# Contracting the carried-in values over a whole tile, and issuing the two heads of a pair alternately

## The edit

The carried-in matmul contracts over all the rows of the tile in which the last window of the chunk before lies (128, or 96 where that tile has 96 tokens), and reads those rows of `V` and of `band_past`, rather than the 32 rows of that window alone. And the order of the matmuls in a pair of heads is turned round: before, all of the first head and then all of the second; after, both heads' carried-in matmuls, then for each tile both heads' matmuls.

```diff
                     def values(v, pair):
 
                         m, gv = divmod(v, GROUPS)
-                        for hh in range(2):
+
+                        def head(hh):
+
                             h = 2 * pair + hh
                             feat = (GH * gv + h) * DH
-                            rows_out = slice(DH * hh, DH * (hh + 1))
-                            if has_past(m):
-                                j = TL[m - 1] - 1
-                                q = WIN * ((WINS[m - 1] - 1) % WPT)
-                                mm(p_heads[rows_out, pair, 0:WIN], V[q:q + WIN, (m - 1) % 3, j, feat:feat + DH],
-                                   band_past[q:q + WIN, h, :], start=True, stop=False, skip_group_check=True)
-                            for j in range(TL[m]):
-
-                                wide = min(SPAN, TOK[m] - P * j)
-                                last = mm(p_heads[rows_out, pair, P * j:P * j + wide], V[:, m % 3, j, feat:feat + DH],
+                            return h, slice(feat, feat + DH), slice(DH * hh, DH * (hh + 1))
+
+                        if has_past(m):
+                            j = TL[m - 1] - 1
+                            keys = rows_in(m - 1, j)
+                            for hh in range(2):
+                                h, feats, rows_out = head(hh)
+                                mm(p_heads[rows_out, pair, 0:WIN], V[0:keys, (m - 1) % 3, j, feats],
+                                   band_past[0:keys, h, :], start=True, stop=False, skip_group_check=True)
+                        for j in range(TL[m]):
+                            wide = min(SPAN, TOK[m] - P * j)
+                            for hh in range(2):
+                                h, feats, rows_out = head(hh)
+                                last = mm(p_heads[rows_out, pair, P * j:P * j + wide], V[:, m % 3, j, feats],
                                           band[:, j, h, 0:wide], start=(j == 0 and not has_past(m)),
                                           stop=(j == TL[m] - 1), skip_group_check=True)
                         return last
```

## The program it belongs to

```python
def look(t):                      # the window before, then the window itself
    p = jnp.pad(t, ((0, 0), (0, 0), (1, 0), (0, 0), (0, 0)))
    return jnp.concatenate([p[:, :, :nw], p[:, :, 1:]], axis=3)
bk2, bv2 = (look(bk), look(bv))
...
sim = jnp.where(mask, -jnp.finfo(sim.dtype).max, sim)
attn = jax.nn.softmax(sim, -1)
out = jnp.einsum('bhwij,bhwje->bhwie', attn, bv2)     # HEADS = 16, DIM_HEAD = 64, WINDOW = 32
...
for i in range(DEPTH):            # DEPTH = 6
    x = attn_layer(shift_tokens(x), ...) + x
    x = ffn_layer(shift_tokens(x), ...) + x
```

## Baseline

| | |
|---|---|
| time, median of 2 runs | 1347.41 us (1347.16 to 1347.65) |
| the profiled execution: time, span of the slowest core | 1356.68 us, 1354.9 us |
| spans of the eight cores | 1333.1 to 1354.9 us |
| mean granted TensorE clock of the cores | 0.832 to 0.866 |
| TensorE matmul / weight load busy | 1153.0 us (85%) / 857.1 us (63%) |
| VectorE / ScalarE / GpSimd busy | 964.8 us (71%) / 846.0 us (62%) / 497.1 us (37%) |
| line 486, matmul over the tiles of keys | 1344 records, 205.7 us busy, mean 340 ns |
| idle time before line 486 | 21.2 us, 15.3 us of it until ScalarE's line 777 |
| chain of waits | TensorE 54%, VectorE 20%, ScalarE 15%, issue 8% |

### One profiled run, no edit

One profiled execution on the slowest core, in us unless ns is written; L12 is line 12 of the kernel. 1 busy time (PEld: TensorE's weight loads), 2 busy tenths in 40 slices (PEclk: granted clock), 3 DMA queues, 4 the chain that ended last, 5 costly groups with the idle time before them and its releaser, 6 DMA issues.

```text
span 1354.9 us, 29546 instructions; the slowest of 8 cores (1333.1 to 1354.9 us)
## 1 busy us (share of the span) xinstructions
PE 1153.0 (85%) x10970; PEld 857.1 (63%) x11042; DVE 964.8 (71%) x2122; ACT 846.0 (62%) x1912; POOL 497.1 (37%) x463
## 2 busy tenths in 40 slices
PE   3688988999998899999866688989888889899896
PEld 2566666667666676777643556666666666676674
DVE  2887797787788789678624586686866876957762
ACT  2566586685675776668532366576666766756653
POOL 5443343443334435334300243343432443433320
PEclk9898898987787988788878678887977997968776
DMA  7200210210110021021100120210210210200000
GB/s 216 60 12 1 56 41 1 55 41 1 45 41 11 2 58 38 2 56 41 63 1 1 36 60 1 56 41 1 56 41 2 56 41 29 67 2 5 13 1 6
DMA packets 65469, 46.04 MB, mean 34 GB/s; under 512 B 52016, under 2 KB 53808, under 8 KB 65072
## 3 DMA queue, kind: packets, MB, share of 16 engines
q1 hardware_dynamic: 65328, 44.15, 13.0%
HBM read 37.67 MB, written 0.18 MB: 28 GB/s over the span
## 4 chain that ended last, share of the span: by engine, by line
PE 54%; DVE 20%; ACT 15%; issue 8%; DMA 1%; DVEq 0%; SPq 0%; POOL 0%; ACTq 0%; POOLq 0%
PE psum L486 12%; PE psum L391 6%; PE psum L571 5%; PE psum L453 4%; PE psum L503 4%; DVE q_terms L1039 4%; PE psum L456 4%; PE psum L481 4%; PE psum L454 3%; ACT band L777 3%; ACT band L769 3%; PE psum L401 3%; PE psum L601 3%; DVE newton L944 2%; ACT L829 2%
## 5 line engine op out<-in xcount | busy, mean ns | idle before, releaser
L486 PE MATMUL psum<-band,V 128*64 128x128 f32 (+2 forms) x1344 | 205.7, 340 | 21.2 <-ACT band L777 15.3
L503 PE MATMUL psum<-khat,q_rotated 128*32 128x256 f32 x2608 | 188.6, 425 | 24.0 <-issue 16.7
L1305 POOL TENSOR_TENSOR probs<-probs,inv_sum 128x512 f32<-128x512 f32 (+1 forms) x96 | 89.8, 935 | 305.6 <-DVE inv_sum L1009 305.6
L1312 POOL TENSOR_TENSOR k_rotated<-k_terms 128x512 f32<-128x512 f32 (+2 forms) x96 | 106.8, 1113 | 190.6 <-DVE k_terms L1039 190.1
L791 ACT ACTIVATE khat<-k_normed 32x512 f32<-32x512 f32 (+2 forms) x192 | 107.8, 562 | 91.7 <-DVE k_normed L1052 89.4
L1318 POOL TENSOR_TENSOR q_rotated<-q_terms 128x512 f32<-128x512 f32 (+2 forms) x96 | 107.4, 1118 | 153.7 <-DVE q_terms L1039 153.7
L486 PEld LDWEIGHTS psum<-band,V 128*64 128x64 f32 x1344 | 133.1, 160 | 41.7 <-ACT band L777 20.4
L391 PEld LDWEIGHTS psum<-inv_rows,row_sel 128*128 128x128 f32 x768 | 101.1, 203 | 86.6 <-DVE inv_rows L947 81.2
L391 PE MATMUL psum<-inv_rows,row_sel 128*128 128x64 f32 (+1 forms) x768 | 109.8, 289 | 52.7 <-DVE inv_rows L947 52.6
L1039 DVE SCALAR_TENSOR_TENSOR k_terms<-psum,vecs,rotary 128x512 f32<-128x512 f32 (+2 forms) x192 | 118.4, 658 | 42.7 <-ACT squares L797 42.7
L453 PE MATMUL psum<-xs,wqk_split 128*128 128x256 f32 (+2 forms) x384 | 134.6, 350 | 14.6 <-ACT xs L735 12.7
(11 more groups left out here) (128 smaller groups left out, 2268.8 us busy)
## 6 DMA issues: line engine op xcount, KB each, us to landing
wqk<-w_qk_dram SPq DMA_DIRECT2D x48, 256.0 KB, 5.7
wv<-w_v_dram SPq DMA_DIRECT2D x12, 512.0 KB, 6.8
wo<-w_o_dram SPq DMA_DIRECT2D x12, 512.0 KB, 4.4
khat<-khat SPq DMA_DIRECT2D x48, 128.0 KB, 2.5
rotary<-rot_dram SPq DMA_DIRECT2D x2, 2048.0 KB, 11.8
w<-w_dram SPq DMA_DIRECT2D x12, 341.0 KB, 4.7
w<-w_dram SPq DMA_DIRECT2D x12, 192.0 KB, 3.3
V<-mask_dram SPq DMA_DIRECT2D x1, 768.0 KB, 6.1
```

Source lines behind the costliest of these rows:

```text
L486: last = mm(p_heads[rows_out, pair, P * j:P * j + wide], V[:, m % 3, j, feat:feat + DH], band[:, j, h, 0:wide], start=(j == 0 and not has_ ...
L503: last = mm(bank[WIN * q:WIN * (q + 1), j * width:(j + 1) * width], qr[:, ab, WIN * w:WIN * (w + 1)], khat[:, gv, ab, :, WIN * w:WIN * (w ...
L1312: tt(k_rotated[:, :, 0:t], k_terms[:, 0::2, 0:t], k_terms[:, 1::2, 0:t], ALU.add).then_inc(k_rot, 1)
```

## Timing with the edit

The kernel now needs 5.9% less time.

The kernel after is faster: 0.941 of the time of the kernel before, with a 95% interval of 0.937 to 0.945. On 1347.41 us that is 1268 us (1262 to 1274), 79 us less. The forecast was 1301 us and 46 us less; the range began at 1272.

What follows compares the result with a forecast made beforehand. The prediction took TensorE as the bound, matmuls busy 85% of the span and 54% of the chain of waits. Savings of 30 + 13 + 3 = 46 us gave 1301 us, between 1272 and 1330.

Steps and rivals of the forecast that it cites:

- The long calls come from the 32-row matmul between the heads: TensorE, calls with carried-in values: a 32-row matmul stops neighbouring heads overlapping, adding 2.5 us to a first-stack call.
- Alternation adds little, 0.1 us in each of 48 calls: TensorE, the other 48 calls: alternating heads may give 0.1 us each, 5 us, half of it counted.
- A call gets 2.1 us shorter in the first stack and 1.3 us in the second: Calls with carried-in values, 24 per stack: to 1.9 and 1.0 us, so 50 and 32 us off.
- The sum of 87 us: TensorE's time saved in all: 50 us first stack, 32 us second stack, 5 us alternation.
- 60% of the first stack's part and 40% of the second's reach the end: Share of TensorE's saving that shortens the kernel, as VectorE and ScalarE take over: 30 and 13 us.
- A lower clock under denser work might take a little back: Granted clock, whole kernel: denser work could lower it slightly; with heads soon off the path, only 15 us left, 1332 us.

## Looking back

### Why the direction was right and the size too small

In what follows a call is the work of `heads` for one group of four heads; there are 24 calls with carried-in values in each stack. The main cause of the measured outcome: before, every head with carried-in values began with a matmul over 32 rows, so that TensorE changed between 32-row and 128-row matmuls eight times in a call of four heads, and at each change the overlap of neighbouring heads ended. Such a call took 3.51 us in the first stack and 2.43 us in the second at full clock; after the change 1.43 and 0.89 us. That is 24 x 2.08 + 24 x 1.54 = 87 us of TensorE's time, and nearly all of it arrived: the kernel takes 0.941 (0.937 to 0.945) of its time, 79 us less. With the calls stretched to 3.53 and 2.53 us again, by repeating the new 128-row matmul and without any 32-row one, the kernel took 1.005 of the time before.

Point by point:

- **The long calls come from the 32-row matmul between the heads.** Right. With the whole tile alone, in the old order, the ratio was 0.943. The forecast's reading, that heads overlap where all contract over 128 rows, is what the rows show: two heads' eight records take 0.64 us without a change between them, and one head's four take 0.63 us between two changes. The Trainium skill, in "TensorEngine Tiling (Array Packing)", section "Key Properties", says that changing the tiling mode drains the engine and that different tiles can execute in parallel; by these two numbers this trace agrees with both, as the overlap is there within a group and ends at the changes.
- **Alternation adds little, 0.1 us in each of 48 calls.** It added less once the whole tile is there: calls without carried-in values went from 1.22 to 1.20 us and from 1.15 to 1.09 us, under 2 us in sum where 5 were allowed; the whole tile with and without alternation, 0.941 and 0.943, can't be told apart. But the two halves of the change are not additive. Alternation alone, with 32 rows, gave a ratio of 0.954 already, as it puts the two carried-in matmuls of a pair side by side and leaves both heads in one group: a call took 1.82 us in the first stack, four fifths of the way.
- **A call gets 2.1 us shorter in the first stack and 1.3 us in the second.** The first was met (2.08 us), in part by luck: the rows that it was worked out from stood at a granted clock of 0.81, which made the call 3.98 us rather than 3.51 and the one without carried-in values 1.46 us rather than 1.22, while the carried-in records were put at 60 ns each and cost 29 ns ((1.43 - 1.20)/8). The second was somewhat low (1.54 us). The sum of 87 us, 5 of them for alternation, was met as well, by 87 us without it.
- **60% of the first stack's part and 40% of the second's reach the end.** This is the step that failed. By the mean of the cores the first stack got 46 us shorter (695.1 to 649.5 us, for 50 us of shorter calls) and the second 35 us (598.8 to 564.2 us, for 37 us): 91% and 94%. These shares set spans at the granted clock against calls at full clock. With every call taken as it ran, at full or at half clock, the carried-in calls of a core fell from 180 to 75 us in sum, and the 80 us by which the mean span fell are 76% of that (75% and 78% by stack), still far above the forecast's shares. The shares had been guessed from VectorE's 71% and ScalarE's 62% busy time, over the whole span, and cut down from a chain of waits that said more: four fifths of the two lines' busy time lay on it.
- **A lower clock under denser work might take a little back.** Wrong in sign. TensorE spent 311 us at half clock in an undisturbed profile of the kernel before and 241 us after, in the two stacks, on average over the cores. What a microsecond at half clock costs was fitted over the stacks of eight profiles, eight cores each, with one length for each kernel: 0.31 us in the first stack and 0.32 us in the second, with residuals of 1.1 and 1.3 us. The 71 us less are thus worth an estimated 22 us. This leaves 58 us of the 87, two thirds, as what the shorter calls give at the same clock: 74% in the first stack and 57% in the second. The forecast's shares were somewhat too low even there; by this fit the larger part of the miss, 22 of some 34 us, was the clock. It is a fit over cores and profiles; no run held the clock fixed.

The repeated matmuls brought the time at half clock back to 302 us without any 32-row one, so it doesn't need those. But it isn't set by the length of the calls alone: with alternation alone, over 32 rows, the calls were only 18 us longer in sum than after the full change ((1.82 - 1.43) x 24 + (1.27 - 0.89) x 24), and the time at half clock was 286 us rather than 241; in three of its four runs (in the fourth, cores 0 to 3 had a far lower clock) the mean clock was 0.880 to 0.883, against 0.892 to 0.902 in 11 of 12 after the full change. With all four 32-row matmuls of a call together, and calls only 7 us longer in sum, it was 229 us. What sets the time at half clock stays open. The number of half-clock stretches hardly moved (43 on a core before, 41 after); they got shorter, from 7.6 to 6.1 us on average. They begin where TensorE stands more than usual: in the 2 us ahead of a fall its matmuls were busy for 0.56 of the time on the slowest core of the undisturbed profile before and 0.53 after, against 0.85 and 0.82 over the span. No run moved those waits alone.

### What to carry to other kernels

Where small matmuls of another height stand between large ones, don't price them by their own columns: compare the starts of the records around them with a call that has none. Then either bring them to the same height (with the other rows zero: here the operand was already cleared, and the padded call took 1.54 us, the gathered one 1.60) or put them side by side in one group; here gathering them gave as much (0.943) as padding them (0.943). And where such a group lies on the chain of waits, as four fifths of its busy time did here, expect most of what it loses to arrive (80 of 87 us here), and leave room for the granted clock to move with it.

### What the runs showed of the hardware

- A group of fp32 matmuls into one half of the output's rows (64 columns of weights) and a group into both halves took the same time: 0.63 us for four records of one head, 0.64 us for eight of two heads. They needn't be issued alternately for that: with the whole tile and the heads one after the other in the program, the second head's first record started when only one of the first head's four records over the tiles of keys had started, in all of 176 calls, and sixteen records without carried-in ones took 1.22 us a call, 1.20 when alternate.
- A whole-tile matmul with 32 columns is cheap when it stands among its like: 72 more records lengthened a call by 2.10 us, 29 ns each.
- TensorE has a granted level of 0.81 besides full and half clock. It stood for 146 to 294 us on each core in one profile of the kernel before, and in none of the other; in the profile of the kernel after it stood for 94 us, on cores 4 and 5 alone, in the second stack. By the fit above a microsecond of it costs 0.05 us, about 12 us of mean span in the profile where all cores had it. In the profile with the repeated matmuls cores 2 and 3 had it in the first stack and their neighbours 0 and 1 only in the second. The Trainium skill, in "TensorE: Matmul & The Clock Gate", section "Seeing it yourself", describes a limit of 13/16 of the clock that, once three cores of a die run dense matmuls, takes the whole die and holds while the load lasts. The level, 0.81, agrees with this trace; but here it held pairs of cores, and it went away while the same kind of step went on: cores 4 and 5 of the kernel before had it from 154 to 313 us and not again.
